# Storing the order-B one-hots once and loading them in both emission passes of a graph network

## The chip, the cores and the metric

The kernel runs on one core of a Trainium2 chip. The metric is the device time of one execution in microseconds (us); less is better. The time before is the median of three runs.

## The reference

Four layers of a graph network run over 12,500 nodes with 32 features and 400,000 edges, each followed by a residual sum and a layer norm. All four gather rows of nodes by the edges' ends and add results back by node. Cut to what matters:

```python
x = _layernorm(x + _L0_gnn_ref(x, attn_w, src, dst))          # attention: segment max, exp, segment sum
x = _layernorm(x + _L1_gnn_ref(x, edge_index, edge_attr_16, ...))  # flow: MLP of [x_f, x_p, attr] both ways
x = _layernorm(x + _L2_gnn_ref(x, edge_index, edge_attr_2, ...))   # spline: 25 weights per node pair
x = _layernorm(x + _L3_gnn_ref(x, W, b, src, dst))            # mean of neighbours: x[edge_src] by edge_dst
# inside L1:  flow_fwd = concat([x[future], x[past], edge_attr]);  flow_bwd = concat([x[past], x[future], edge_attr])
# inside L3:  summed = segment_sum(x[edge_src], edge_dst)
```

## The kernel before

**Orders and chunks.** At its start the kernel sorts the edges into two orders: order A by blocks of 128 destination nodes, and order B by blocks of 128 source nodes. An order has CHX = 944 chunks of 512 edges (TPC = 4 groups of 128); all edges of a chunk belong to one block. Reading one block's rows for a chunk is a matrix product: a one-hot `onT` of 128 nodes x 512 edges in bf16 is the stationary operand, and the block's table (three bf16 parts that add up to the f32 value) is the moving one.

**How a one-hot is made.** TensorE spreads the 4 x 128 node ids of a chunk over all partitions (`spread_rows`, four matmuls, line 159) into PSUM; VectorE compares them with each partition's number (`by_node`, one 128x512 instruction, line 165).

**The record pass** (lines 606 to 720, tiles named `_sb` and `_b`) goes over order B for layer 0. Per chunk: VectorE and TensorE work out a row index (`compare`, `shift`, `index`), GpSimd gathers the edges' records with an indirect DMA (`fetch`), ScalarE keeps index and ids, TensorE spreads the ids, VectorE makes the one-hot into one of two buffers, TensorE reads the nodes' rows (12 matmuls of 33 columns), ScalarE copies them, and SyncE stores them in `s_src_rows`. The next pass makes the one-hots of order A and stores them in `dst_one_hots`; the attention, flow and spline passes load these.

**The emission passes.** `emit` is called twice. `emit("fs", ...)` in layer 1 writes, for each edge of order B, its source node's 128 f32 values (`flow_src`, 256 KB a chunk), with the two halves of 64 swapped. `emit("xs", ...)` in layer 3 writes 96 bf16 values (`x3_src`, 96 KB a chunk). Per chunk: TensorE `spread_ids`, VectorE `by_nodes`, TensorE `read` (12 matmuls of 128 columns for fs, 4 of 96 for xs), ScalarE `keep` (two copies for fs, one for xs), SyncE `store`. `onT` and PSUM have two buffers each. Nothing else runs in these passes: `clear_semaphores()` ends each with a barrier of all engines, and so does every other pass.

**Order of the work.** `staggered` unrolls a loop by `ring` chunks (RING = 4 or DEEP = 8) and writes out by hand, for each engine, in which order its stages run and by how many chunks each lags. Every engine, SyncE too, runs its own instructions strictly in that order. `load_blocks` loads the block numbers of four chunks into registers. `went_on` adds one to a semaphore behind a wait, so that the wait is an instruction of its own (line 85). Line 1991 is the loop's own bookkeeping, lines 118 and 121 the block registers.

Of the kernel before, what the change touches and what calls it, by code (L numbers as in the profile page):

```python
# [53 lines left out]
def build(nc, t):  # L54

    with ExitStack() as top:
# [33 lines left out]
        edges_a = dram("edges_a", (GX, TPC * REC))  # L90
        s_src_rows = dram("s_src_rows", (GX, TPC * SW))
        dst_one_hots = dram("dst_one_hots", (CHX, P, CE), BF16)
        flow_src = dram("flow_src", (GX, TPC * 2 * FH))
        flow_back = dram("flow_back", (GX, TPC * HW))
        spline_msgs = dram("spline_msgs", (GX, TPC * D))
# [510 lines left out]
        with ExitStack() as ctx:  # L606
            ge = sbuf(ctx, "ge_b", [NB + 1, 2, P], BF16)
            idx = sbuf(ctx, "idx_sb", [P, DEEP, 1], I32)
            rec = sbuf(ctx, "rec_sb", [P, DEEP, TPC, REC])
            onT = sbuf(ctx, "onT_sb2", [P, 2, CE], BF16)  # L610
            rows = sbuf(ctx, "rows_sb", [P, DEEP, TPC, SW])
            ps_x = [psum(ctx, f"ps_shift_b{k}", 512) for k in range(2)]
            ps_i = [psum(ctx, f"ps_i_sb{k}", 512) for k in range(2)]
            ps_r = [psum(ctx, f"ps_r_sb{k}", 512) for k in range(2)]
            rec_in, kept = sems(ctx, "b_rec", DEEP), sems(ctx, "b_kept", DEEP)
            names = ("b_ge", "b_shift", "b_idx", "b_idxk", "b_rel", "b_spread", "b_onT", "b_read", "b_rows", "b_tick")
            ge_ok, shift_ok, idx_ok, idx_kept, rel_ok, spread_ok, onT_ok, read_ok, rows_ok, tick = (sem(ctx, n) for n in names)
            dest = s_src_rows.rearrange("(c p) w -> c p w", p=P)
            with nc.Block() as block:
                @block.sync  # L620
                def _(sp):
                    for r in range(DEEP):
                        sp.sem_inc(kept[r], 16)

                    def store(c, u, r):
                        sp.wait_ge(rows_ok, c + 3)
                        sp.dma_start(dest[c], rows[:, r].rearrange("p j w -> p (j w)")).then_inc(kept[r], 16)

                    staggered(sp, (0, store), chunks=CHX, ring=DEEP)
                    for r in range(DEEP):  # L630
                        sp.wait_ge(kept[r], 16 * (CHX // DEEP + 1))

                @block.gpsimd
                def _(pool):
# [32 lines left out]
                @block.tensor  # L667
                def _(pe):
                    def shift(c, u, r):
                        pe.wait_ge(ge_ok, c + 1)  # L670
                        pe.wait_ge(idx_ok, c + 1)
                        group_shift(pe, ps_x[r % 2][:, 0:1], ge[:, r % 2, :], blk_b, 1, c, r).then_inc(shift_ok, 1)

                    def spread_ids(c, u, r):
                        pe.wait_ge(rel_ok, c + DEEP + 1)
                        pe.wait_ge(onT_ok, c + 1)
                        spread_rows(pe, ps_i[r % 2], src_rel, c).then_inc(spread_ok, 1)

                    def read(c, u, r):
                        load_blocks(pe, blk_b, c, r, 1)  # L680
                        pe.wait_ge(onT_ok, c + 3)
                        pe.wait_ge(rows_ok, c + 1)
                        b = block_of(pe, r, 1)
                        for j in range(TPC):
                            for k in range(3):
                                last = pe.matmul(ps_r[r % 2][:, j * SW:(j + 1) * SW], onT[:, r % 2, j * P:(j + 1) * P],
                                                 S_parts[:, bass.ds(b, 1), k, :].rearrange("p o f -> p (o f)"),
                                                 start=k == 0, stop=k == 2)
                        last.then_inc(read_ok, 1)

                    staggered(pe, (8, read), (5, spread_ids), (0, shift), chunks=CHX, ring=DEEP)

                @block.vector
                def _(dve):
# [18 lines left out]
                    def by_nodes(c, u, r):  # L713
                        dve.wait_ge(spread_ok, c + 1)
                        went_on(dve, dve_went_on)
                        dve.wait_ge(read_ok, c + 1)
                        by_node(onT[:, r % 2, :], ps_i[r % 2][:]).then_inc(onT_ok, 1)

                    staggered(dve, (0, compare), (1, index), (6, by_nodes), chunks=CHX, ring=DEEP)
        clear_semaphores()  # L720
# [421 lines left out]

        def emit(name, table, width, out_dt, dest, summed_parts, swap):

            with ExitStack() as ctx:
                onT = sbuf(ctx, f"onT_{name}", [P, 2, CE], BF16)
                rows = sbuf(ctx, f"rows_{name}", [P, RING, TPC, width], out_dt)
                ps_i = [psum(ctx, f"ps_i_{name}{k}", 512) for k in range(2)]
                ps_x = [psum(ctx, f"ps_x_{name}{k}", 512) for k in range(2)]
                kept = sems(ctx, f"{name}_kept")  # L1150
                spread_ok, onT_ok, read_ok, rows_ok = (sem(ctx, f"{name}_{n}") for n in ("spread", "onT", "read", "rows"))
                dest_chunks = dest.rearrange("(c p) w -> c p w", p=P)
                with nc.Block() as block:
                    @block.sync
                    def _(sp):
                        for r in range(RING):
                            sp.sem_inc(kept[r], 16)

                        def store(c, u, r):
                            sp.wait_ge(rows_ok, c + 3)  # L1160
                            sp.dma_start(dest_chunks[c], rows[:, r].rearrange("p j w -> p (j w)")).then_inc(kept[r], 16)

                        staggered(sp, (0, store), chunks=CHX)
                        for r in range(RING):
                            sp.wait_ge(kept[r], 16 * (CHX // RING + 1))

                    @block.tensor
                    def _(pe):
                        def spread_ids(c, u, r):
                            pe.wait_ge(onT_ok, c + 1)  # L1170
                            spread_rows(pe, ps_i[r % 2], src_rel, c).then_inc(spread_ok, 1)

                        def read(c, u, r):
                            load_blocks(pe, blk_b, c, r)
                            pe.wait_ge(onT_ok, c + 3)
                            pe.wait_ge(rows_ok, c + 1)
                            b = block_of(pe, r)
                            for j in range(TPC):
                                o = onT[:, r % 2, j * P:(j + 1) * P]
                                if summed_parts:  # L1180
                                    for k in range(3):
                                        last = pe.matmul(ps_x[r % 2][:, j * width:(j + 1) * width], o,
                                                         table[:, bass.ds(b, 1), k, :].rearrange("p o f -> p (o f)"),
                                                         start=k == 0, stop=k == 2)
                                else:
                                    last = pe.matmul(ps_x[r % 2][:, j * width:(j + 1) * width], o,
                                                     table[:, bass.ds(b, 1), :, :].rearrange("p o k f -> p (o k f)"),
                                                     start=True, stop=True)
                            last.then_inc(read_ok, 1)

                        staggered(pe, (0, spread_ids), (1, read), chunks=CHX)

                    @block.scalar
                    def _(act):
                        def keep(c, u, r):
                            act.wait_ge(read_ok, c + 3)
                            act.wait_ge(kept[r], came(u, 1))
                            x = ps_x[r % 2][:, 0:TPC * width].rearrange("p (j w) -> p j w", j=TPC)
                            if swap:
                                h = width // 2  # L1200
                                act.copy(rows[:, r, :, 0:h], x[:, :, h:])
                                act.copy(rows[:, r, :, h:], x[:, :, 0:h]).then_inc(rows_ok, 1)
                            else:
                                act.copy(rows[:, r], x).then_inc(rows_ok, 1)

                        act.sem_inc(rows_ok, 2)
                        staggered(act, (1, keep), chunks=CHX)

                    @block.vector
                    def _(dve):  # L1210
                        dve.sem_inc(onT_ok, 2)
                        dve.sem_inc(read_ok, 2)

                        def by_nodes(c, u, r):
                            dve.wait_ge(spread_ok, c + 1)
                            went_on(dve, dve_went_on)
                            dve.wait_ge(read_ok, c + 1)
                            by_node(onT[:, r % 2, :], ps_i[r % 2][:]).then_inc(onT_ok, 1)

                        staggered(dve, (0, by_nodes), chunks=CHX)  # L1220
            clear_semaphores()

        def collect(name, source, idx_table, rel, blk, width, dt, sums):
# [812 lines left out]
```

## Time and profile before

| | us |
|---|---|
| time before, median of 3 runs (22586.84 to 22594.14) | 22592.48 |
| the profiled execution, its own time | 22611.42 |
| its span | 22609.0 |
| record pass, 944 chunks | 1976 |
| emission fs, 944 chunks | 1356 |
| emission xs, 944 chunks | 1119 |

The profile lists one execution. PE is TensorE's matmul side, PEld its weight load, DVE VectorE, ACT ScalarE, POOL GpSimd, SP SyncE; SPq is the DMA queue that SyncE issues to. "Idle before" is the time in which the engine had nothing running just ahead of a group of instructions, with the releaser that ended it; "issue" is time for which the profile shows no releaser. Passes are separated by barriers, so a pass that gets longer adds its own difference to the end.

### The profile page before, as it was taken

The page shows a single profiled execution, that of the slowest core. Times are in us where ns is not written, and L with a number is a line of the kernel's source. Part 1 is how long each engine was busy: PE and PEld are TensorE (multiplying, and loading weights), DVE is VectorE, ACT ScalarE, POOL GpSimd, SP SyncE. Part 2 cuts the span into 40 slices and gives each one's busy share as a digit, 9 for nine tenths or more (in the row PEclk, how much of TensorE's full clock was granted, in tenths as well). Part 3 has the DMA queues.
Part 4 walks back from the last instruction along what each step waited for, and adds up shares of the span by engine and source line. Part 5 has one row for each costly group of instructions (what it writes and reads, how often), then busy time and mean ns, then how long its engine had stood idle before and what let it go on. Part 6 is the DMA issues. An engine that isn't in the chain of part 4 may idle for free. (4 is left out here: it accounts for less than half of the span.)

```text
span 22609.0 us, 673722 instructions
## 1 busy us (share of the span) xinstructions
PE 18726.0 (83%) x174034; PEld 16031.5 (71%) x174035; DVE 15296.9 (68%) x37510; ACT 6135.0 (27%) x21497; POOL 10585.4 (47%) x12591
## 2 busy tenths in 40 slices
PE   9888888878877778988889999778999997778533
PEld 9777777756667776776777777666999996555322
DVE  7666666655568888875555555665888876656665
ACT  0111111112224542223443333112333331124211
POOL 0677777744444446650013333772222237700475
PEclk9555555555559999999999999998999999955555
DMA  2011111122234454453457777333233321222223
GB/s 118 23 26 26 26 26 26 26 51 64 64 79 132 132 131 120 124 104 149 183 196 229 230 230 210 99 100 55 84 84 84 84 74 49 49 53 83 75 70 57
DMA packets 2158240, 2163.03 MB, mean 96 GB/s; under 512 B 365594, under 2 KB 1863514, under 8 KB 2150490
## 3 DMA queue, kind: packets, MB, share of 16 engines
q1 hardware_dynamic: 1634906, 1330.94, 19.2%
q0 software_dynamic: 387328, 769.26, 14.6%
q10 hardware_dynamic: 135936, 61.93, 1.0%
q8 instruction: 40, 0.66, 0.0%
q14 instruction: 30, 0.25, 0.0%
HBM read 1330.55 MB, written 830.18 MB: 96 GB/s over the span
## 5 line engine op out<-in xcount | busy, mean ns | idle before, releaser
L442 POOL DMA_INDIRECT edges_a<-rec_s,slot x3136 | 3053.3, 974 | 1574.9 <-issue 1543.0
L1402 POOL DMA_INDIRECT rows<-flow_src,idx x944 | 906.8, 961 | 3063.6 <-ACT idx L1412 3036.1
L494 PE MATMUL ps_l<-places,onT_s 98*128 98x98 f32 x6272 | 1929.5, 452 | 0.0
L1238 POOL DMA_INDIRECT rows_xd<-x_src,idx_xd x944 | 999.3, 1059 | 1629.6 <-ACT idx_xd L1248 1424.4
L494 PEld LDWEIGHTS ps_l<-places,onT_s 98*128 98x128 f32 x6272 | 1720.4, 335 | 33.3 <-issue 0.2
L1733 PE MATMUL ps_v<-w_lo,U_lo 128*128 128x160 f32 x7552 | 1721.4, 310 | 0.0
L1735 PE MATMUL ps_v<-w_hi,U_hi 128*128 128x160 f32 x7552 | 1642.6, 299 | 0.0
L812 PE MATMUL ps_s_sa<-ident,rows_sa 128*128 128x128 f32 x7552 | 1137.8, 296 | 378.2 <-DVE s_max L863 303.0
L640 POOL DMA_INDIRECT rec_sb<-edges_a,idx_sb x944 | 892.5, 945 | 1107.4 <-ACT src_rel L654 738.8
L769 POOL DMA_INDIRECT rows_sa<-s_src_rows,idx_sa x944 | 892.4, 945 | 1011.4 <-DVE idx_sa L602 584.3
L541 DVE TENSOR_TENSOR picked<-ps_l,on_src_s 128x392 f32<-128x392 f32 x784 | 444.4, 567 | 1342.2 <-PE ps_l L496 1342.2
L812 PEld LDWEIGHTS ps_s_sa<-ident,rows_sa 128*128 128x128 f32 x7552 | 958.3, 198 | 451.9 <-DVE s_max L863 316.7
L1488 DVE TENSOR_TENSOR pre<-ps_h,rows 128x512 f32<-128x512 f32 x944 | 653.2, 692 | 922.9 <-PE ps_h L1453 886.8
L921 POOL DMA_INDIRECT rows_e<-s_src_rows,idx_e x944 | 1018.4, 1079 | 542.8 <-issue 343.8
L1323 PE MATMUL ps_s_pb<-on_pb,rows_pb 128*32 128x128 f32 x7552 | 963.4, 274 | 348.6 <-DMA rows_pb<-spline_msgs,idx_pb 286.5
L1735 PEld LDWEIGHTS ps_v<-w_hi,U_hi 128*128 128x128 f32 x7552 | 1231.1, 190 | 0.0
L1323 PE MATMUL ps_s_fb<-on_fb,rows_fb 128*65 128x128 f32 x7552 | 987.3, 278 | 291.7 <-DMA rows_fb<-flow_back,idx_fb 231.3
L1733 PEld LDWEIGHTS ps_v<-w_lo,U_lo 128*128 128x128 f32 x7552 | 1205.2, 190 | 0.0
L1261 PE MATMUL ps_s_xd<-rows_xd,on_xd 128*128 128x96 bf16 x3776 | 461.5, 272 | 889.8 <-DMA rows_xd<-x_src,idx_xd 832.3
L961 PE MATMUL ps_s_e<-on_e,H_e 128*33 128x128 f32 x7552 | 1030.1, 281 | 155.6 <-DVE sums_T L129 116.7
L1323 PEld LDWEIGHTS ps_s_pb<-on_pb,rows_pb 128*32 128x32 f32 x7552 | 761.2, 109 | 550.8 <-issue 212.0
L165 DVE TENSOR_SCALAR onT_fs<-ps_i_fs,node_id 128x512 bf16<-128x512 f32 x944 | 709.0, 751 | 645.4 <-PE ps_i_fs L159 645.4
(279 smaller groups left out, 49908.1 us busy)
## 6 DMA issues: line engine op xcount, KB each, us to landing
flow_src<-rows_fs SPq DMA_DIRECT2D x944, 256.0 KB
onT<-dst_one_hots SPq DMA_DIRECT2D x1888, 128.0 KB
flow_back<-H SPq DMA_DIRECT2D x944, 130.0 KB
dst_one_hots<-onT_sa SPq DMA_DIRECT2D x944, 128.0 KB
onT_e<-dst_one_hots SPq DMA_DIRECT2D x944, 128.0 KB
rec<-edges_a SPq DMA_DIRECT2D x1888, 64.0 KB
x_src<-rows_xs SPq DMA_DIRECT2D x944, 96.0 KB
s_src_rows<-rows_sb SPq DMA_DIRECT2D x944, 66.0 KB
```

Of the source, the lines that this page charges most:

```text
L442: pool.indirect_dma_start(rows_a, bass.IndirectOffsetOnAxis(ap=slot[:, r, j:j + 1], axis=0), rec[:, r, j, :], None).then_inc(scattered[r], 16)
L494: pe.matmul(ps_l[r % 2][:, j * NB:(j + 1) * NB], onT[:, r % RING, j * P:(j + 1) * P], before, start=True, stop=False)
L640: pool.indirect_dma_start(rec[:, r].rearrange("p j w -> p (j w)"), None, edges_a, bass.IndirectOffsetOnAxis(ap=idx[:, r, :], axis=0)).then ...
L769: pool.indirect_dma_start(rows[:, r].rearrange("p j w -> p (j w)"), None, s_src_rows, bass.IndirectOffsetOnAxis(ap=idx[:, r, :], axis=0)). ...
L812: last = pe.matmul(ps_s[r % 2][:, j * P:(j + 1) * P], rows[:, r, j, D:D + 1].to_broadcast([P, P]), ident[:], start=True, stop=True)
L921: pool.indirect_dma_start(rows[:, r].rearrange("p j w -> p (j w)"), None, s_src_rows, bass.IndirectOffsetOnAxis(ap=idx[:, r, :], axis=0)). ...
L961: last = pe.matmul(ps_s[r % 2][0:D + 1, 0:P], H[:, r % RING, j, :], on[:, r, j, :], start=j == 0, stop=j == TPC - 1)
L1238: pool.indirect_dma_start(rows[:, r].rearrange("p j w -> p (j w)"), None, source, bass.IndirectOffsetOnAxis(ap=idx[:, r, :], axis=0)).then ...
L1323: last = pe.matmul(ps_s[r % 2][0:width, 0:P], rows[:, r, j, :], on[:, r, j, :], start=j == 0, stop=j == TPC - 1)
L1402: pool.indirect_dma_start(rows[:, r, :], None, flow_src, bass.IndirectOffsetOnAxis(ap=idx[:, r, :], axis=0)).then_inc(rows_in[r], 16)
L1733: pe.matmul(o, U_lo[:, r % 2, j * P:(j + 1) * P], w_lo[:].rearrange("k a o -> k (a o)"), start=True, stop=False)
L1735: last = pe.matmul(o, U_hi[:, r % 2, :], w_hi[:, j, :, :].rearrange("k a o -> k (a o)"), start=False, stop=True)
```

## The change

The record pass now stores its one-hots in a new tensor `src_one_hots`, 128 KB a chunk: `onT` gets eight buffers, VectorE waits in `by_nodes` until the store of the buffer's last content has landed, and SyncE issues two DMAs a chunk instead of one. Both emissions lose `spread_ids` and `by_nodes` and load the one-hots instead. The result of a chunk now lies in two PSUM tiles of two groups each; ScalarE copies the first half and VectorE the second. `onT` and `rows` have eight buffers, SyncE loads chunk t and then stores chunk t - 6.

```diff
@@ record pass
-            onT = sbuf(ctx, "onT_sb2", [P, 2, CE], BF16)
+            onT = sbuf(ctx, "onT_sb2", [P, DEEP, CE], BF16)
+                    def store_one_hots(c, u, r):
+                        sp.wait_ge(onT_ok, c + 3)
+                        sp.dma_start(src_one_hots[c], onT[:, r, :]).then_inc(on_kept[r], 16)
-                    staggered(sp, (0, store), chunks=CHX, ring=DEEP)
+                    staggered(sp, (0, store_one_hots), (2, store), chunks=CHX, ring=DEEP)
@@ record pass, VectorE, by_nodes
                         dve.wait_ge(read_ok, c + 1)
-                        by_node(onT[:, r % 2, :], ps_i[r % 2][:]).then_inc(onT_ok, 1)
+                        went_on(dve, dve_went_on)
+                        dve.wait_ge(on_kept[r], came(u, 1, DEEP))
+                        by_node(onT[:, r, :], ps_i[r % 2][:]).then_inc(onT_ok, 1)
@@ emit, SyncE
+                        def load(c, u, r):
+                            if reused(c, DEEP):
+                                sp.wait_ge(read_ok, c - DEEP + 1)
+                                went_on(sp, sp_went_on)
+                            sp.dma_start(onT[:, r, :], src_one_hots[c]).then_inc(onT_in[r], 16)
                         def store(c, u, r):
-                            sp.wait_ge(rows_ok, c + 3)
+                            sp.wait_ge(act_rows, c + 3)
+                            went_on(sp, sp_went_on)
+                            sp.wait_ge(dve_rows, c + 3)
+                            went_on(sp, sp_went_on)
                             sp.dma_start(dest_chunks[c], rows[:, r].rearrange("p j w -> p (j w)")).then_inc(kept[r], 16)
-                        staggered(sp, (0, store), chunks=CHX)
+                        staggered(sp, (0, load), (6, store), chunks=CHX, ring=DEEP)
@@ emit, TensorE
-                        def spread_ids(c, u, r):
-                            pe.wait_ge(onT_ok, c + 1)
-                            spread_rows(pe, ps_i[r % 2], src_rel, c).then_inc(spread_ok, 1)
                         def read(c, u, r):
                             load_blocks(pe, blk_b, c, r)
-                            pe.wait_ge(onT_ok, c + 3)
-                            pe.wait_ge(rows_ok, c + 1)
+                            pe.wait_ge(act_rows, c + 1)
+                            pe.wait_ge(dve_rows, c + 1)
+                            pe.wait_ge(onT_in[r], came(u, 1, DEEP))
...
-                        staggered(pe, (0, spread_ids), (1, read), chunks=CHX)
+                        staggered(pe, (0, read), chunks=CHX, ring=DEEP)
@@ emit, ScalarE and VectorE
+                def keep(eng_copy, r, s):
+                    x = ps_x[r % 2][s][:, 0:half * width].rearrange("p (j w) -> p j w", j=half)
+                    out = rows[:, r, s * half:(s + 1) * half, :]
+                    if not swap:
+                        return eng_copy(out, x)
+                    eng_copy(out[:, :, 0:h], x[:, :, h:])
+                    return eng_copy(out[:, :, h:], x[:, :, 0:h])
+                        def keep_first(c, u, r):
+                            act.wait_ge(read_ok, c + 1)
+                            act.wait_ge(kept[r], came(u, 1, DEEP))
+                            keep(act.copy, r, 0).then_inc(act_rows, 1)
+                        def keep_second(c, u, r):
+                            dve.wait_ge(read_ok, c + 1)
                             went_on(dve, dve_went_on)
-                            by_node(onT[:, r % 2, :], ps_i[r % 2][:]).then_inc(onT_ok, 1)
+                            dve.wait_ge(kept[r], came(u, 1, DEEP))
+                            keep(dve.tensor_copy, r, 1).then_inc(dve_rows, 1)
```

## Rows read from the trace of the kernel before

**Rows 1.** The page: shares of the span, then 40 slices.
```profile
PE 18726.0 (83%) x174034; PEld 16031.5 (71%) x174035; DVE 15296.9 (68%) x37510; ACT 6135.0 (27%) x21497; POOL 10585.4 (47%) x12591
PEclk9555555555559999999999999998999999955555
```
**Rows 2.** Busy time by stage: record, emission fs, collect pb (part), emission xs.
```profile
4677.00:6653.00 1976.00, 1600.85 (x17932) 1212.26 (x17931) 1169.77 (x2830) 473.09 (x2832) 892.49 (x944) 0.50 0.27 64
10274.00:11630.00 1356.00, 1170.32 (x15097) 959.40 (x15096) 708.73 (x944) 610.60 (x1888) 0.00 (x0) 1.00 0.48 183
18300.00:19900.00 1600.00, 1247.79 (x10452) 1044.43 (x10450) 1084.77 (x2410) 286.02 (x1285) 1064.62 (x1185) 0.98 0.25 52
20033.00:21152.00 1119.00, 914.92 (x7544) 637.75 (x7544) 708.03 (x944) 452.21 (x944) 0.00 (x0) 0.50 0.26 83
```
**Rows 3.** Waits in emission fs: total us, times, longest.
```profile
DVE onT_fs L165 <- PE ps_i_fs L159: 645.4, 943, 1.6
PEld ps_x_fs L1182 <- issue: 254.2, 471, 0.9
PE ps_x_fs L1182 <- ACT rows_fs L1202: 152.3, 234, 0.7
```
**Rows 4.** Timeline of emission fs, two chunks of TensorE.
```profile
11004.65 0.26 PEld L159 LDWEIGHTS ps_i_fs<-identb,src_rel 128*128 x4
...
11005.00 0.99 PE L1182 MATMUL ps_x_fs<-flow_parts,onT_fs 128*128 x12
...
11005.77 0.27 PEld L159 LDWEIGHTS ps_i_fs<-identb,src_rel 128*128 x4
```
**Rows 5.** Copies out of PSUM, all passes: line, form, count, busy us, mean ns.
```profile
L1712 ACT COPY U_hi<-ps_hi 128x128 f32<-128x128 f32 x944 | 255.9, 271 | 0.0
L1784 DVE TENSOR_TENSOR U_last<-hat,ps_g 128x128 f32<-128x128 f32 x944 | 264.6, 280 | 0.0
```
**Rows 6.** DMA queue 1 in 10300:11600 (fs), 20100:21100 (xs), 8800:9900 (attention).
```profile
q1 hardware_dynamic: 130550, 237.72, 48.1%
flow_src<-rows_fs SPq DMA_DIRECT2D x907, 256.0 KB
...
q1 hardware_dynamic: 121536, 83.02, 26.4%
x_src<-rows_xs SPq DMA_DIRECT2D x844, 96.0 KB
...
q1 hardware_dynamic: 99363, 90.49, 26.8%
onT_e<-dst_one_hots SPq DMA_DIRECT2D x690, 128.0 KB
```
**Rows 7.** SyncE's DMA issues by time: pass of order A, then flow pass.
```profile
7501.84 0.35 SPq L756 DMA_DIRECT2D dst_one_hots<-onT_sa  x1
7502.45 0.34 SPq L752 DMA_DIRECT2D rec_sa<-edges_a  x1
...
12999.80 0.36 SPq L1391 DMA_DIRECT2D flow_back<-H  x1
13000.48 0.33 SPq L1386 DMA_DIRECT2D rec<-edges_a  x1
13001.00 0.36 SPq L1387 DMA_DIRECT2D onT<-dst_one_hots  x1
```
**Rows 8.** SyncE by line: ns min/median/max, first and last start.
```profile
L1161 SPq FUSED_REGOPS  x1880: 37/44/51, 10282.8 to 21150.9; - x188
L1161 SPq DMA_DIRECT2D flow_src<-rows_fs x944: 332/332/538, 10276.9 to 11628.5; - x189
L1386 SPq FUSED_REGOPS  x940: 37/37/43, 11653.3 to 14078.3; - x188
L755 SPq ALU_OP  x351: 32/33/37, 6661.9 to 8525.6; - x176
L1991 SPq ALU_OP  x112: 32/33/33, 6709.5 to 8488.2; - x112
L1991 SPq FUSED_REGOPS  x112: 41/41/41, 6709.9 to 8488.5; - x112
```
**Rows 9.** Waits in the record pass.
```profile
DVE onT_sb L165 <- PE ps_r_sb L686: 366.3, 938, 1.4
PE ps_r_sb L686 <- issue: 184.8, 235, 1.1
PE ps_shift_b L598 <- DVE ge_b L591: 69.1, 124, 1.2
```
**Rows 10.** Timeline of the record pass: VectorE's compare, then TensorE's shift.
```profile
5606.95 0.30 DVE L591 TENSOR_SCALAR ge_b<-iota_n,chunk_from,first_group 99x128 bf16<-99x128 bf16 x1
5607.36 0.43 PE L598 MATMUL ps_shift_b<-shift_parts,ge_b 99*128 x3 [0.56 <-DVE ge_b L591]
```
**Rows 11.** Timeline of the record pass: four spreads at the lower clock.
```profile
5599.92 0.48 PEld L159 LDWEIGHTS ps_i_sb<-identb,src_rel 128*128 x4
```

More of the change, by code:

```diff
@@ L92, in build @@
         dst_one_hots = dram("dst_one_hots", (CHX, P, CE), BF16)
+        src_one_hots = dram("src_one_hots", (CHX, P, CE), BF16)
         flow_src = dram("flow_src", (GX, TPC * 2 * FH))
@@ L614, in build @@
             ps_r = [psum(ctx, f"ps_r_sb{k}", 512) for k in range(2)]
-            rec_in, kept = sems(ctx, "b_rec", DEEP), sems(ctx, "b_kept", DEEP)
+            rec_in, kept, on_kept = (sems(ctx, n, DEEP) for n in ("b_rec", "b_kept", "b_onkept"))
             names = ("b_ge", "b_shift", "b_idx", "b_idxk", "b_rel", "b_spread", "b_onT", "b_read", "b_rows", "b_tick")
@@ L623, in _ @@
                         sp.sem_inc(kept[r], 16)
+                        sp.sem_inc(on_kept[r], 16)
+                    def store_one_hots(c, u, r):
+                        sp.wait_ge(onT_ok, c + 3)
+                        sp.dma_start(src_one_hots[c], onT[:, r, :]).then_inc(on_kept[r], 16)
                     def store(c, u, r):
@@ L627, in store @@
                         sp.dma_start(dest[c], rows[:, r].rearrange("p j w -> p (j w)")).then_inc(kept[r], 16)
-                    staggered(sp, (0, store), chunks=CHX, ring=DEEP)
+                    staggered(sp, (0, store_one_hots), (2, store), chunks=CHX, ring=DEEP)
                     for r in range(DEEP):
                         sp.wait_ge(kept[r], 16 * (CHX // DEEP + 1))
+                        sp.wait_ge(on_kept[r], 16 * (CHX // DEEP + 1))
                 @block.gpsimd
@@ L685, in read @@
                             for k in range(3):
-                                last = pe.matmul(ps_r[r % 2][:, j * SW:(j + 1) * SW], onT[:, r % 2, j * P:(j + 1) * P],
+                                last = pe.matmul(ps_r[r % 2][:, j * SW:(j + 1) * SW], onT[:, r, j * P:(j + 1) * P],
                                                  S_parts[:, bass.ds(b, 1), k, :].rearrange("p o f -> p (o f)"),
@@ L1143, in emit @@
         def emit(name, table, width, out_dt, dest, summed_parts, swap):
+            half, h = TPC // 2, width // 2
             with ExitStack() as ctx:
[L1146 to L1151, printed above, removed]
-                dest_chunks = dest.rearrange("(c p) w -> c p w", p=P)
+                onT = sbuf(ctx, f"onT_{name}", [P, DEEP, CE], BF16)
+                rows = sbuf(ctx, f"rows_{name}", [P, DEEP, TPC, width], out_dt)
+                ps_x = [[psum(ctx, f"ps_x_{name}{k}{s}", 512) for s in range(2)] for k in range(2)]
+                onT_in, kept = sems(ctx, f"{name}_in", DEEP), sems(ctx, f"{name}_kept", DEEP)
+                read_ok, act_rows, dve_rows = (sem(ctx, f"{name}_{n}") for n in ("read", "act_rows", "dve_rows"))
+                dest_chunks = dest.rearrange("(c p) w -> c p w", p=P)
+                def keep(eng_copy, r, s):
[5 more added lines that the diff above has]
+                    return eng_copy(out[:, :, h:], x[:, :, 0:h])
                 with nc.Block() as block:
@@ L1155, in _ @@
                     def _(sp):
-                        for r in range(RING):
+                        for r in range(DEEP):
                             sp.sem_inc(kept[r], 16)
+                        def load(c, u, r):
[3 more added lines that the diff above has]
+                            sp.dma_start(onT[:, r, :], src_one_hots[c]).then_inc(onT_in[r], 16)
                         def store(c, u, r):
-                            sp.wait_ge(rows_ok, c + 3)
+                            sp.wait_ge(act_rows, c + 3)
+                            went_on(sp, sp_went_on)
+                            sp.wait_ge(dve_rows, c + 3)
+                            went_on(sp, sp_went_on)
@@ L1161, in store @@
                             sp.dma_start(dest_chunks[c], rows[:, r].rearrange("p j w -> p (j w)")).then_inc(kept[r], 16)
-                        staggered(sp, (0, store), chunks=CHX)
-                        for r in range(RING):
-                            sp.wait_ge(kept[r], 16 * (CHX // RING + 1))
+                        staggered(sp, (0, load), (6, store), chunks=CHX, ring=DEEP)
+                        for r in range(DEEP):
+                            sp.wait_ge(kept[r], 16 * (CHX // DEEP + 1))
@@ L1177, in read @@
+                            pe.wait_ge(dve_rows, c + 1)
+                            pe.wait_ge(onT_in[r], came(u, 1, DEEP))
                             b = block_of(pe, r)
                             for j in range(TPC):
-                                o = onT[:, r % 2, j * P:(j + 1) * P]
+                                o = onT[:, r, j * P:(j + 1) * P]
+                                out = ps_x[r % 2][j // half][:, j % half * width:(j % half + 1) * width]
                                 if summed_parts:
@@ L1181, in read @@
                                     for k in range(3):
-                                        last = pe.matmul(ps_x[r % 2][:, j * width:(j + 1) * width], o,
-                                                         table[:, bass.ds(b, 1), k, :].rearrange("p o f -> p (o f)"),
+                                        last = pe.matmul(out, o, table[:, bass.ds(b, 1), k, :].rearrange("p o f -> p (o f)"),
                                                          start=k == 0, stop=k == 2)
                                 else:
-                                    last = pe.matmul(ps_x[r % 2][:, j * width:(j + 1) * width], o,
-                                                     table[:, bass.ds(b, 1), :, :].rearrange("p o k f -> p (o k f)"),
+                                    last = pe.matmul(out, o, table[:, bass.ds(b, 1), :, :].rearrange("p o k f -> p (o k f)"),
@@ L1188, in read @@
                                                      start=True, stop=True)
                             last.then_inc(read_ok, 1)
-                        staggered(pe, (0, spread_ids), (1, read), chunks=CHX)
+                        staggered(pe, (0, read), chunks=CHX, ring=DEEP)
                     @block.scalar
                     def _(act):
[L1195 to L1204, printed above, removed]
@@ L1206, in _ @@
-                        act.sem_inc(rows_ok, 2)
-                        staggered(act, (1, keep), chunks=CHX)
+                        def keep_first(c, u, r):
+                            act.wait_ge(read_ok, c + 1)
+                            act.wait_ge(kept[r], came(u, 1, DEEP))
+                            keep(act.copy, r, 0).then_inc(act_rows, 1)
+                        act.sem_inc(act_rows, 2)
+                        staggered(act, (0, keep_first), chunks=CHX, ring=DEEP)
                     @block.vector
@@ L1210, in _ @@
                     def _(dve):
[L1211 to L1215, printed above, removed]
+                        def keep_second(c, u, r):
+                            dve.wait_ge(read_ok, c + 1)
                             went_on(dve, dve_went_on)
-                            dve.wait_ge(read_ok, c + 1)
-                            by_node(onT[:, r % 2, :], ps_i[r % 2][:]).then_inc(onT_ok, 1)
@@ L1220, in _ @@
-                        staggered(dve, (0, by_nodes), chunks=CHX)
+                            dve.wait_ge(kept[r], came(u, 1, DEEP))
+                            keep(dve.tensor_copy, r, 1).then_inc(dve_rows, 1)
+                        dve.sem_inc(dve_rows, 2)
+                        staggered(dve, (0, keep_second), chunks=CHX, ring=DEEP)
             clear_semaphores()
```

## The prediction

> **What bounds the kernel now.** I read the page first. TensorE is busy for 83% of the span and VectorE for 68%, but these are means over passes that differ, and the granted clock stands at half in slices 2 to 12 and again in the last five, otherwise near full [rows 1]. So I took busy time by stage next. The change touches three stages [rows 2]: the record pass (1976 us, 2.09 us a chunk), emission fs (1356 us, 1.436 a chunk) and emission xs (1119 us, 1.185 a chunk). Barriers stand between the passes, so what a pass gains or loses arrives at the end undiluted, and the last chain of waits, which lies behind all three, says nothing about them.
>
> No engine is busy all the time in an emission. In fs TensorE has 1170 of 1356 us, VectorE 709, ScalarE 611 [rows 2]. The waits show a ring: VectorE waits 645 us for the spread ids, TensorE waits 152 us for ScalarE's copies, and 254 us of "issue" stand ahead of its weight loads [rows 3]. When nothing holds it up, TensorE takes 1.12 us for one chunk's spread and read together (11004.65 to 11005.77 in [rows 4]), against the mean of 1.436. So fs is a chain through three engines with two buffers, and TensorE is nearest to a floor. SyncE issues one DMA a chunk there and has no part in it.
>
> **The emissions, what goes.** Four matmuls and the 0.75 us comparison leave (709 us of VectorE in each emission, [rows 2]). What is left for TensorE is surely below 1.12 us a chunk. The copies shrink to two of 128 elements on each of two engines. The nearest rows are 271 ns on ScalarE and 280 ns on VectorE for 128x128 out of PSUM [rows 5], so about 0.56 us on each, side by side. With two PSUM buffers one chunk's copies lie under the next chunk's matmuls. The ring of two chunks is 0.99 us of matmuls [rows 4] + 0.56 of copies + some 0.3 for signals and issue (an estimate of mine), 1.85 us or 0.93 a chunk. None of these holds a chunk above 1.12 us.
>
> **The emissions, what comes: the transfers.** In fs the DMA engines were busy 48.1% of 1300 us for 907 stores, 0.69 us a chunk. The same one-hot load in the attention pass cost 26.8% of 1100 us for 690 loads, 0.43 us a chunk. For xs the store costs 26.4% of 1000 us over 844, 0.31 us [rows 6]. Together that is 1.12 us a chunk in fs and 0.74 in xs, if the packets simply add up.
>
> **The emissions, what comes: SyncE's own time.** This is what I take to be the new bound. SyncE now issues two DMAs a chunk and goes through three waits, each an instruction of its own, all in strict order. I price it from start to start where nothing was waited for:
> - from one issue to the next without a wait between (flow pass, 13000.48 to 13001.00) 0.52 us [rows 7];
> - from a store to a load with one wait between (7501.84 to 7502.45) 0.61 us [rows 7]. The store there is issued in 0.35 us where that of fs takes 0.33 [rows 8], so 0.02 us of it are the store's and one passed wait costs 0.07;
> - from store to load with a wait and one register instruction (12999.80 to 13000.48) 0.68 us [rows 7], so such an instruction costs 0.07 more.
>
> A chunk of the new loop is then: store to load 0.61 - 0.02 = 0.59; load to store with two waits 0.52 + 2 x 0.07 = 0.66; the address work of line 1161 takes 44 ns where line 1386 takes 37 [rows 8], + 0.01; register instructions 351 in 944 chunks in the pass with the same offsets, lag 6 and ring 8 [rows 8], 0.37 x 0.07 = 0.03; the loop's turn, 6709.5 to 6709.9 [rows 8], 0.4 us every eighth chunk, + 0.05. The sum is 1.34 us, above every other bound: 1.12 for the transfers, 1.12 for TensorE. Between a chunk's load and its store lie six chunks, 8 us; read and copies take 1.6 of them, so 6 us are left for the load's flight, and the waits that SyncE meets should be passed already. Bounds: the register instructions can be none (1.31) or one for the load and almost one for the store (1.42).
>
> A chunk costs the same 1.34 us in both emissions, because an issue's length does not follow the bytes (332 ns for 2 KB rows, [rows 8]). fs goes from 1356 to 944 x 1.34 + 3 = 1268 us (3 us: the first load has to arrive), a gain of 88. xs goes from 1119 to 1268 us, a loss of 149. Together + 61 us. The work that left xs was never worth 1.34 us a chunk: TensorE, VectorE and ScalarE lose most of their work, and SyncE, which was hidden at one issue a chunk, becomes the limit.
>
> A rule of the Trainium skill speaks against this. The row shows 0.52 us of SyncE's time from one issue to the next [rows 7] beside 0.43 us of DMA time for the load's 128 KB [rows 6]. The page "DMA: Bandwidth & Descriptors", section "Issuing engines are not separate DMA queues", says that the time a sequencer takes to initiate a DMA "is usually small relative to the DMA itself". By the rule the next bound would set the pace, which is the second rival below; by the row it does not.
>
> **The record pass.** SyncE's two issues are 1.2 to 1.3 us a chunk under 2.09 us: hidden, and they would cost only above 2.09. The additional 128 KB store adds about 0.4 us of DMA time a chunk to a share of 0.27 [rows 2]: hidden. What can show is VectorE: behind the wait for TensorE's read, which it meets on 938 of 944 chunks [rows 9], there now is one more instruction ahead of the comparison, 0.1 us (VectorE's waits are not listed with a length; 0.07 on SyncE is the nearest row). Queued behind it are the next chunk's `compare` and `index`. TensorE's `shift` waits for that compare on 124 of 944 chunks, 69 us in all [rows 9], as at 5607.36 [rows 10]: there the 0.1 us passes on one for one, 12 us. On the other chunks TensorE is held by its own issue. Since engines so tightly coupled pass on more than the profile attributes to them, and gathers may land somewhat later behind the stores, I take 25 us; bounds 0 and 944 x 0.1 = 94 us.
>
> **The sum.** + 61 + 25 = + 86 us. The profiled execution took 22611 us (span 22609), 19 us above the median of the runs; a difference of passes carries over, so 22592 + 86 = 22678 us.
>
> **Rivals.**
> 1. *SyncE is the bound, but cheaper.* Break-even of the emissions alone is (1356 + 1119 - 6) / 1888 = 1.308 us a chunk. At 1.26 us (no register instruction, the loop's turn hidden) the emissions save 90 us and the whole comes to about 22530. For it: each price rests on differences of 0.07 us. Against it: the parts are read from issues with nothing between them.
> 2. *SyncE does not bind* (the other side: faster). Then fs is held by the transfers at 1.12 us a chunk and xs by TensorE's ring at about 0.75: 944 x 1.87 = 1765 us, 710 less, and with the record pass 22592 - 710 + 25 = 21907 us. It decides if the two issues and their waits take less than 1.12 us a chunk together. Against it: 0.52 us between two issues without a wait, already 1.04 us.
> 3. *The record pass takes the whole 0.1 us and more*, 94 us or, with late gathers, up to 200: 22750 to 22850. For it: 366 us of VectorE waiting for TensorE there [rows 9] show a tight coupling. Against it: VectorE is busy only 1170 of 1976 us [rows 2].
> 4. *The clock falls in fs.* It was granted in full, with TensorE 86% busy; at 0.99 us in 1.34 it would be 74% busy. The collect pass had 78% at 0.98, but xs 82% at 0.50 [rows 2]. At the lower clock four weight loads spread over 0.48 us [rows 11], 0.12 each; twelve are 1.44 us, so fs becomes 1360 us and the time 22770.
>
> **How the numbers follow.** Chances: SyncE binds at 1.31 to 1.42 us with a record pass between 0 and 60 us, 0.60 (22600 to 22850, likeliest 22680); rival 1, 0.12; rival 2, 0.10; rival 3, 0.11; rival 4, 0.07. The predicted time is that of the first. The range leaves out rival 2, part of rival 1 and the far end of rival 3: 22510 to 22830. About 0.2% (45 us) is what a measurement of this kernel can tell from no change. Faster: all of rival 2, most of rival 1, 0.20. Same (22547 to 22638): the low end of the forecast and part of rival 1, 0.17. Slower: the rest, 0.63.
>
> **What the profile after would show.** Right: both emissions last nearly the same, about 1268 us, though one stores 256 KB and the other 96 KB a chunk; SyncE's issues there follow each other at 0.59 and 0.66 us without gaps, TensorE waits for the one-hot's DMA, and the DMA share in fs is about 0.8. Wrong: emissions of different lengths, with TensorE waiting for ScalarE or VectorE and SyncE waiting for `act_rows` or `dve_rows`. The record pass should be 1976 to 2070 us, with more wait of `ps_shift_b` for `ge_b`. What would make the prediction wrong above all is the price of an issue: 0.05 us a chunk moves the time by 94 us.

## The result and the profile after

The changed kernel takes 22708.31 us (median of 5 runs, 22703.74 to 22718.1) against 22591.14 us (5 runs, 22586.84 to 22594.14): ratio 1.0053, 95% interval 1.0038 to 1.0068. It is slower by 117 us where 86 were forecast; the time lies in the forecast range of 22510 to 22830 us.

Busy time by stage of the changed kernel (record pass, emission fs, emission xs). The columns, here and in [rows 2], are: the stretch and its length in us; the busy us, with the number of instructions in brackets, of PE, PEld, DVE, ACT and POOL; the granted clock; the DMA share; GB/s.

```profile
4677.00:6653.00 1976.00, 1599.40 (x17885) 1209.26 (x17885) 1146.98 (x2816) 467.71 (x2818) 882.72 (x938) 0.50 0.49 126
...
10274.00:11580.00 1306.00, 930.08 (x11317) 714.23 (x11314) 460.24 (x1888) 409.42 (x1888) 0.00 (x0) 0.99 0.87 284
19974.00:21244.00 1270.00, 470.85 (x3776) 273.76 (x3776) 337.04 (x944) 300.32 (x944) 0.00 (x0) 0.50 0.57 170
```

Against [rows 2], fs went from 1356 to 1306 us (1.383 us a chunk), xs from 1119 to 1270 us. TensorE's, VectorE's and ScalarE's busy time fell in both. xs needs half the busy time of TensorE that it had (471 of 915 us) and lasts 151 us longer. From the first to the last read of its stage (TensorE's matmuls on the one-hots), the record pass grew from 1966 to 1971 us, fs fell from 1353 to 1306 and xs grew from 1117 to 1268 us. Each of the other passes moved by less than 30 us up or down, and together they give about -5 us. The spans of the two profiled executions differ by 104 us, which is what the three stages (+5, -47, +151) and these 5 us add up to. The medians differ by 13 us more, because the profiled execution of before lay 20 us above its median and that of after 7.

The waits of emission xs after (total us, times, longest):

```profile
PEld ps_x_xs L1210 <- issue: 1034.6, 943, 40.7
ACT rows_xs L1167 <- PE ps_x_xs L1210: 990.1, 943, 22.6
DVE rows_xs L1167 <- PE ps_x_xs L1210: 935.1, 943, 4.2
PE ps_x_xs L1210 <- DMA onT_xs<-src_one_hots: 658.6, 681, 40.5
```

ScalarE and VectorE wait for TensorE, and TensorE waits for the one-hot's load. Read alone, this looks like a slow transfer. But the DMA share there is only 0.57. What is late is the issue of the load. SyncE's own queue by time, emission fs and then xs (start, length of the issue):

```profile
10904.64 0.35 SPq L1188 DMA_DIRECT2D flow_src<-rows_fs  x1
10905.36 0.34 SPq L1181 DMA_DIRECT2D onT_fs<-src_one_hots  x1
...
10909.90 0.35 SPq L1188 DMA_DIRECT2D flow_src<-rows_fs  x1
10910.95 0.34 SPq L1181 DMA_DIRECT2D onT_fs<-src_one_hots  x1
...
20101.41 0.34 SPq L1181 DMA_DIRECT2D onT_xs<-src_one_hots  x1
20102.08 0.35 SPq L1188 DMA_DIRECT2D x_src<-rows_xs  x1
20102.69 0.34 SPq L1181 DMA_DIRECT2D onT_xs<-src_one_hots  x1
...
20105.96 0.35 SPq L1188 DMA_DIRECT2D x_src<-rows_xs  x1
20106.88 0.34 SPq L1181 DMA_DIRECT2D onT_xs<-src_one_hots  x1
20107.62 0.35 SPq L1188 DMA_DIRECT2D x_src<-rows_xs  x1
```

In xs it is load to store 0.67 us, store to load 0.61, over and over. The exceptions are the loop's turn (0.92, 20105.96 to 20106.88) and three loads to stores in eight that hold a register instruction (0.74, 20106.88 to 20107.62). The forecast had 0.66 and 0.59. The view of SyncE's waits, asked for 10300 to 11550 and for 20000 to 21200, is empty: in both emissions SyncE waits for nothing. (The same view does list waits of SyncE in the kernel with two chunks a DMA, below.)

### The profile page after: what moved, and what is told of

Same layout as the page of the kernel before. It is cut to its first block and busy times, and to the rows that moved or that the text cites. A ratio compares the mean times of both kernels' runs of the same rounds, so it can differ in the third digit from the quotient of the medians.

```text
span 22713.0 us, 664696 instructions
## 1 busy us (share of the span) xinstructions
PE 18029.3 (79%) x166482; PEld 15403.4 (68%) x166483; DVE 14661.2 (65%) x38454; ACT 5776.5 (25%) x21497; POOL 10555.1 (46%) x12591
## 5 line engine op out<-in xcount | busy, mean ns | idle before, releaser
L1207 PE MATMUL ps_x_fs<-flow_parts,onT_fs 128*128 x11328 | 931.6, 222 | 385.4 <-DMA onT_fs<-src_one_hots 162.5
L1315 POOL DMA_INDIRECT rows_pb<-spline_msgs,idx_pb x944 | 990.5, 1049 | 325.6 <-issue 206.6
```

Source lines behind the costliest of these rows:

```text
L1207: last = pe.matmul(out, o, table[:, bass.ds(b, 1), k, :].rearrange("p o f -> p (o f)"), start=k == 0, stop=k == 2)
L1315: pool.indirect_dma_start(rows[:, r].rearrange("p j w -> p (j w)"), None, source, bass.IndirectOffsetOnAxis(ap=idx[:, r, :], axis=0)).then ...
```

## The experiments

**Record pass alone.** The kernel of before with the changed record pass; `emit` is that of before. Two of the changed lines, against the kernel before:

```diff
-                    staggered(sp, (0, store), chunks=CHX, ring=DEEP)
+                    staggered(sp, (0, store_one_hots), (2, store), chunks=CHX, ring=DEEP)
...
+                        dve.wait_ge(on_kept[r], came(u, 1, DEEP))
```

> Only the record pass is changed: it stores its one-hots and VectorE has the additional wait; both emissions are those of before, so nothing loads what is stored. My theory after the traces of both kernels: the record pass gets at most 10 us longer (1966 to 1972 us there), so the time is 22590 to 22605 us, no change against before. Rival (rival 3 of the prediction, and my own +25 us): the wait and the stores cost 25 to 94 us: 22615 to 22685 us.

Measured: 22624.83 us against 22612.66 on the same chip, ratio 1.0006 (0.9996 to 1.0015). The median is 12 us higher. The interval (-9 to +34 us) doesn't separate this from nothing, nor from the low end of the rival. The time itself lies above what I had expected, mostly because this chip ran the kernel before at 22612.66 us and not at 22591. What decides is the stage in the traces, before and then this kernel:

```profile
L686 PE MATMUL ps_r_sb<-S_parts,onT_sb x11328: 189/193/235, 4684.9 to 6650.9; 128*128 x199
L693 PE MATMUL ps_r_sb<-S_parts,onT_sb x11328: 189/193/235, 4687.7 to 6664.0; 128*128 x199
```

With the last matmul's length the stage took 1976.6 us against 1966.2, and between 1971 and 1977 us in every kernel that has the new record pass. The record pass costs 5 to 10 us. The rival, 25 us and more, is out by the stage, and not by the time alone.

**Emission xs as before.** Record pass and fs changed, xs not (`emit_old` is the `emit` of before):

```diff
-        emit("xs", X_parts, 3 * D, BF16, x3_src, False, False)
+        emit_old("xs", X_parts, 3 * D, BF16, x3_src, False, False)
```

> The record pass and emission fs are those of the changed kernel, emission xs is that of before. If xs alone makes the kernel slower (SyncE's 1.34 us a chunk against 1.185), the 150 us go away and the time is 22708 - 151 = 22557 us, 34 us below before (ratio 0.9985). Rival: the loss is shared with other passes (flow pass, last collect pass, barriers); then more than 22600 us is left.

Measured: 22574.43 us, ratio 0.9982 (0.9972 to 0.9992), 38 us below before; 34 were expected. Its busy time by stage:

```profile
10281.00:11589.00 1308.00, 930.36 (x11328) 714.21 (x11328) 461.07 (x1886) 409.00 (x1887) 0.00 (x0) 0.99 0.87 283
19995.00:21111.00 1116.00, 914.66 (x7540) 636.25 (x7539) 707.50 (x943) 450.74 (x943) 0.00 (x0) 0.50 0.26 83
```

fs keeps its gain and xs returns to its old length. The whole loss of the changed kernel sits in xs.

**A third issue a chunk in xs**, tiny, into a tile that nobody reads:

```diff
                             sp.dma_start(onT[:, r, :], src_one_hots[c]).then_inc(onT_in[r], 16)
+                            if name == "xs":
+                                sp.wait_ge(extra_in[r], came(u, 1, DEEP))
+                                went_on(sp, sp_went_on)
+                                sp.dma_start(extra[:, r, :], src_one_hots[c][:, 0:32]).then_inc(extra_in[r], 16)
```

> As the changed kernel, but SyncE issues a third, tiny DMA a chunk in emission xs (64 bytes a partition into a tile that nobody reads) behind one more wait. If the time of xs is the sum of what SyncE issues, a chunk costs 1.34 + 0.52 + 0.07 = 1.93 us and xs grows from 1268 to 1822 us, the time to 23260 us. Rival (the pace of xs comes from latencies or from the bytes moved): xs stays within 30 us of 1268.

Measured (a single run, as are the next two; on this chip the kernel before took 22603 us): 23257 us, xs from 1270 to 1816 us. SyncE's queue and the stage:

```profile
20101.08 0.33 SPq L1184 DMA_DIRECT2D onT_xs<-src_one_hots  x1
20101.60 0.33 SPq L1188 DMA_DIRECT2D extra_xs<-src_one_hots  x1
20102.35 0.36 SPq L1195 DMA_DIRECT2D x_src<-rows_xs  x1
20102.96 0.33 SPq L1184 DMA_DIRECT2D onT_xs<-src_one_hots  x1
```
```profile
19974.00:21790.00 1816.00, 471.44 (x3776) 273.52 (x3776) 342.77 (x946) 300.01 (x944) 0.00 (x0) 0.50 0.45 123
```

546 us more for 944 issues of 8 KB each, with one wait each, is 0.58 us apiece; 0.59 were expected. In the rows the store follows the load after 1.27 us instead of 0.74; part of the rest is a longer turn of the loop (1.06 us from store to load instead of 0.92). The DMA share fell (0.57 to 0.45). The stage follows what SyncE has to issue, not the bytes.

**Two more passed waits in xs**, no DMA:

```diff
+                            if name == "xs":
+                                sp.wait_ge(act_rows, c + 3)
+                                went_on(sp, sp_went_on)
+                                sp.wait_ge(dve_rows, c + 3)
+                                went_on(sp, sp_went_on)
                             sp.dma_start(dest_chunks[c], ...)
```

> As the changed kernel, but in emission xs SyncE waits twice more a chunk for semaphores that have already been passed, each with its signal; no DMA is added. If passed waits cost SyncE 0.07 us each, xs grows by 0.14 us a chunk, from 1268 to 1400 us (time 22840 us). Rival (only the issue of a DMA counts and waits hide behind it): xs stays at 1268 us.

Measured (a single run): 22886 us, xs 1435 us, where 1400 were expected. From load to store 0.82 us where the changed kernel has 0.67:

```profile
20101.61 0.34 SPq L1181 DMA_DIRECT2D onT_xs<-src_one_hots  x1
20102.43 0.35 SPq L1193 DMA_DIRECT2D x_src<-rows_xs  x1
20103.08 0.34 SPq L1181 DMA_DIRECT2D onT_xs<-src_one_hots  x1
```

165 us over 1888 waits is 0.087 us each, of which 0.075 stand in these rows. Most of the rest is not the waits' own: the loop's turn is longer in this kernel too (1.05 us from store to load instead of 0.92). A wait that is already passed is not free on an engine that sets the pace.

**Fewer bytes loaded in fs**, the same instructions; the other three quarters of each one-hot stay zero, so most of what fs writes is missing:

```diff
...
+                            if name == "fs":
+                                sp.dma_start(onT[:, r, 0:CE // 4], src_one_hots[c][:, 0:CE // 4]).then_inc(onT_in[r], 16)
```

> As the changed kernel, but in emission fs only the first quarter of each one-hot is loaded (256 bytes a partition instead of 1024); the rest of the tile is zero, so three quarters of the result are zero. SyncE's instructions are the same. The forecast of 1.34 us a chunk missed fs (1.383) and hit xs (1.343). If SyncE's instructions take longer under a DMA share of 0.87, fs falls to 1.34 to 1.35 us a chunk, 1268 to 1275 us. Rival (the 0.04 us are from the longer read of 12 matmuls or the four copies): fs stays at 1306 us. If instead the transfers bound fs, it would fall far below 1.34.

Measured (a single run): 22761 us, fs 1302 us:

```profile
10288.00:11590.00 1302.00, 932.94 (x11327) 721.33 (x11326) 461.30 (x1888) 409.39 (x1888) 0.00 (x0) 0.99 0.61 213
```

The DMA share fell from 0.87 to 0.61 and fs by 4 us, which is less than fs differs among the kernels that have it unchanged (1299 to 1308 us from first to last read). My theory that SyncE's instructions get longer under a busy DMA falls. It also rules out the transfers as the bound of fs. And xs, whose instructions this kernel leaves alone, took 1295 us from first to last read instead of 1268. Its loop's turn takes 1.13 us from store to load there, not 0.92:

```profile
20100.53 0.35 SPq L1196 DMA_DIRECT2D x_src<-rows_xs  x1
20101.66 0.34 SPq L1189 DMA_DIRECT2D onT_xs<-src_one_hots  x1
```

**The loads issued by ScalarE**, the stores by SyncE (`load` moves to ScalarE as it is):

```diff
-                        staggered(sp, (0, load), (6, store), chunks=CHX, ring=DEEP)
+                        staggered(sp, (0, store), chunks=CHX, ring=DEEP)
...
-                        staggered(act, (0, keep_first), chunks=CHX, ring=DEEP)
+                        staggered(act, (0, load), (6, keep_first), chunks=CHX, ring=DEEP)
```

> As the changed kernel, but ScalarE issues the loads of both emissions; SyncE issues the stores alone, so each has one issue a chunk. If SyncE's issue time is the bound: fs falls to the transfers' 1.12 us a chunk (1057 us), xs to ScalarE's issue, cast and waits, about 1.1 us (1040 us): 22708 - 249 - 228 = 22230 us. Rival (the transfers bind fs already at 87% DMA share, and latency binds xs): fs stays at 1306, xs at 1268 us, time 22700 us.

Measured: 21913.78 us, ratio 0.9694 (0.9677 to 0.971); first to last read 995 us in fs and 777 us in xs. It is 316 us better than I expected: fs by 62, xs by 263. Inner stretches, fs and xs, and the two queues in that of fs (913 stores on q1, 913 loads on q10):

```profile
10300.00:11260.00 960.00, 764.51 (x10941) 650.79 (x10939) 445.81 (x1824) 395.60 (x1824) 0.00 (x0) 1.00 1.04 374
19700.00:20400.00 700.00, 405.68 (x3396) 246.35 (x3396) 298.00 (x849) 269.94 (x849) 0.00 (x0) 0.50 0.92 278
```
```profile
q1 hardware_dynamic: 131289, 239.06, 65.6%
q10 hardware_dynamic: 131272, 119.54, 38.1%
```

**Two chunks a DMA**, SyncE alone:

```diff
+                            if r % 2:
+                                return
...
-                            sp.dma_start(onT[:, r, :], src_one_hots[c]).then_inc(onT_in[r], 16)
+                            sp.dma_start(onT[:, r:r + 2, :], src_one_hots[bass.ds(c, 2)].rearrange("k p e -> p k e")
+                                         ).then_inc(onT_in[r // 2], 16)
```

and the same for the store.

> As the changed kernel, but each load and each store of the emissions moves two chunks, so SyncE issues half as many DMAs for the same bytes. If an issue costs its 0.5 us whatever it moves, SyncE needs 0.67 us a chunk: fs falls to 1.12 us a chunk by the transfers (1057 us), xs to about 0.8 us (755 us): 22708 - 249 - 513 = 21946 us. Rival: an issue's time follows its descriptors, so a double DMA costs double and nothing is gained: 22700 us.

Measured: 21900.95 us, ratio 0.9686 (0.967 to 0.9702). On another chip, in a second run, 21866.83 us against 22586.64, ratio 0.9679 (0.9663 to 0.9695). fs takes 981, xs 784 us: the forecast of 21946 us had fs 76 us too slow and xs 29 us too fast. The busy time of inner stretches, fs and xs, and the load's issue (ns min/median/max):

```profile
10300.00:11260.00 960.00, 767.14 (x11099) 657.42 (x11097) 452.51 (x1852) 401.52 (x1852) 0.00 (x0) 1.00 1.04 379
19700.00:20400.00 700.00, 359.40 (x3370) 244.16 (x3368) 290.50 (x843) 265.19 (x843) 0.00 (x0) 0.50 0.91 276
```
```profile
L1183 SPq DMA_DIRECT2D onT_fs<-src_one_hots x472: 377/378/1631, 10277.5 to 11254.7; - x158
```

SyncE's waits in the same stretches, fs and xs:

```profile
SPq L85 <- ACT rows_fs L1169: 233.3, 356, 1.6
SPq L85 <- ACT rows_xs L1167: 41.0, 109, 0.9
```

An issue for 256 KB takes 378 ns where one for 128 KB takes 338: the double load costs SyncE 0.04 us more, not twice as much. In fs the DMA share is 1.04 now, at 379 GB/s, and SyncE waits again: the transfers have become the bound. In xs SyncE waits for only 41 of 700 us and still nearly sets the pace. All DMAs of this kernel go through SyncE's queue, so the gain is not that of a second queue.

**Both at once.** Against the kernel with pairs:

```diff
...
-                            sp.dma_start(onT[:, r:r + 2, :], ...)
+                            act.dma_start(onT[:, r:r + 2, :], ...)
```

> Both at once: DMAs of two chunks, the loads issued by ScalarE, the stores by SyncE. If emission fs is now held by the transfers (DMA share 1.04 with either edit alone), the second edit gives nothing there: 980 to 995 us. xs had a DMA share of 0.91 to 0.92 and could fall to its transfers' 0.74 us a chunk, 700 us: 21820 us. Rival (the issue time is still the bound in both): fs and xs both fall well below 980 and 777 us, the time below 21800 us. Second rival: xs is held by the ring of matmuls and copies and stays at 777 us or above: 21900 us.

Measured: 21801.98 us, ratio 0.9654 (0.9638 to 0.967). The kernel with pairs alone, on the same chip, was expected thus:

> The kernel with DMAs of two chunks once more, on the chip of the combined one, to compare the two: 21901 us as before, ratio to before 0.9686; if the combined one is better by its forecast, it is 80 us below.

The combined one is 65 us below it, where 80 were expected. fs stays as it was (987 us, 982 in pairs alone on this chip), xs falls from 778 to 697. Inner stretches of both:

```profile
10300.00:11240.00 940.00, 747.11 (x10800) 639.99 (x10800) 439.10 (x1802) 390.73 (x1802) 0.00 (x0) 1.00 1.04 376
19600.00:20300.00 700.00, 389.11 (x3624) 262.39 (x3624) 339.73 (x917) 274.14 (x907) 0.00 (x0) 0.50 0.94 297
```

Both emissions now run at a DMA share near 1 (1.04 and 0.94), fs at 1.05 and xs at 0.74 us a chunk. This is the best version found: 785 us below before, with the same bytes loaded and stored as in the changed kernel.

## Why the prediction was right, and where its sizes were off

**The bound.** Right, and shown from both sides. SyncE waits for nothing in either emission after; one more issue or two more waits lengthen xs by about their own prices; half the issues, or half of them on another engine, take over 300 us off each emission against before, and SyncE then waits again. The sentence that the two emissions would last nearly the same, though one stores 256 KB and the other 96 KB a chunk, holds within 36 us (1306 and 1270 us by stage).

**The price of a chunk.** 1.34 us was forecast for both. From the first to the last read xs took 1268 us (1.343 a chunk) and fs 1306 us (1.383), 38 us more than its 1268. Term by term:

- Store to load was put at 0.59 us and takes 0.61 in both emissions. The prediction took 0.02 off for a shorter store, but the stores of the changed kernel are issued in 0.35 us like those of its row, not in 0.33. This is the term that was undersized: 18 us in each emission.
- Load to store takes the forecast 0.67 us (0.66 + 0.01), and the register instructions came as forecast, 0.37 a chunk (702 in 1888) at 0.07 us:

```profile
L1184 SPq ALU_OP  x702: 37/37/40, 10277.3 to 21233.2; - x176
```

- The loop's turn was put at 0.4 us in eight chunks. It adds 0.44 in fs (store to load 1.05 us, 10909.90 to 10910.95) but only 0.31 in xs (0.92): 5 us more and 11 us less than forecast.
- In fs one other store to load in each turn takes 0.72 us instead of 0.61 (10904.64 to 10905.36). Nothing was put down for it: 13 us.

In fs these add up, 36 of the 38 us. In xs they partly cancel, so that the forecast met 1268 to the microsecond is partly luck. The DMA load is not the cause, as the quarter loads showed. Why the same code turns faster in one place than in another stays open. Most of the difference lies between the loop's branch and SyncE's next instruction: 0.27 us in fs, 0.14 in xs, and 0.28 in the xs of the quarter-load kernel, whose instructions are those of the changed kernel.

**The emissions in sum.** Forecast -88 in fs and +149 in xs, measured -50 and +151 by stage (-47 and +151 from first to last read). xs is the loss, because what left it was worth 1.185 us a chunk and what came costs 1.34. That the time came within 31 us of the forecast owes something to luck too: fs was some 40 us slower than forecast and the two profiled executions add 13, but the record pass was some 20 us cheaper and the other passes 5.

**The transfers.** Forecast hidden, at 1.12 us a chunk in fs and 0.74 in xs if packets add up. In fs they take 1.04 us when they bind. The kernel with the loads on ScalarE prices the two apart: the stores take 0.656 x 960 / 913 = 0.69 us of DMA time a chunk, as forecast, and the loads 0.381 x 960 / 913 = 0.40, where I had worked out 0.43 from the attention pass. Whether the gathers beside them made the loads dearer there is not shown. The rest of the gap is that the DMA share reads above 1: 1.09 us of DMA time fitted into 1.05 us. Nor is DMA time a fixed price. In fs of the changed kernel, where SyncE bound, it was 0.87 x 1306 / 944 = 1.20 us a chunk. So the sum of 1.12 was no floor, and fs came out better than expected with the loads on ScalarE and with pairs. The 0.74 of xs was met by the combined kernel.

**The record pass.** 25 us were forecast, 5 to 10 measured. The step that failed is that the wait's 0.1 us passes on one for one where `shift` waits for `ge_b`. That wait, 69 us in 124 chunks before [rows 9], is gone from the view of the stage after. In its place TensorE's `read` waits for the one-hot in 113 chunks, 61 us in all, where it had hardly done so before (0.3 us, once). VectorE's wait for TensorE did grow, from 366 us [rows 9] to 486 us:

```profile
DVE onT_sb L166 <- PE ps_r_sb L693: 486.0, 935, 1.8
DVE idx_sb L603 <- PE ps_shift_b L599: 201.1, 400, 0.7
PE ps_r_sb L693 <- DVE onT_sb L166: 61.3, 113, 0.6
ACT src_rel L661 <- DMA rec_sb<-edges_a,idx_sb: 125.9, 102, 2.5
```

But its wait for `shift` fell, from 328 to 201 us. The two nearly cancel: VectorE has slack, and what came mostly moved its idle time from one wait to another. That is read from the waits; no run changes the additional wait alone. The DMA share rose from 0.27 to 0.49 and ScalarE waits longer for gathers (126 us, 47 before), yet almost nothing of it reaches the end.

**The rivals.** A cheaper SyncE is out by the rows. "SyncE does not bind" is out for this kernel, but its time, 21907 us, is near what came of taking SyncE's bound away (21901 and 21914 us). That is partly luck: with pairs fs was 76 us faster than the 1057 us that this rival gives it, and xs 76 us slower than its 708. The rule of the Trainium skill that the prediction quotes (page "DMA: Bandwidth & Descriptors", section "Issuing engines are not separate DMA queues"), that initiating a DMA is usually small beside the DMA, does not hold here: 0.61 us of SyncE from store to load against 0.43 us of DMA time for the 128 KB [rows 6], and the sum of both issues, 1.34 us, is above that of both transfers. The clock stayed at 0.99 of full in fs with TensorE 71% busy, so that rival is out too. The record pass at 94 us and more is out by its 5 to 10 us.

## What to carry to other kernels

Work that is stored once and loaded again is paid on the issuing engine too: add up what one chunk makes SyncE do, start to start, with every wait and register instruction, and compare it with the chunk's time as you do for any other engine. When a compute engine waits for a DMA while the DMA share is far below 1 (0.57 in xs here), look at the issuing queue before the transfer. If the queue has no gaps, put two chunks into one DMA or give the loads to another engine with time to spare; here either made a loss of 0.5% into a gain of 3%.

## What the runs showed that I had not expected

- An issue of twice as many rows took 378 ns instead of 338.
- The DMA share read 1.04 when the transfers bound fs, at 379 GB/s of loads and stores together; the sum of the single prices had given 1.12 us a chunk where 1.04 were needed.
- DMA time a chunk is no constant: the same 384 KB a chunk of fs took 1.20 us of it when SyncE bound and 1.09 when the transfers did.
- ScalarE issued the loads of xs (0.34 us each) beside its casts at 0.82 us a chunk in all, where I had expected 1.1 us.
- The same loop with the same instructions took between 1268 and 1295 us in different kernels, most of it in the loop's turn.
